# Moving two-operand adds of a state-space scan off the VectorE, onto accumulating DMAs and ScalarE

**Trace summary.** The page is one execution under the profiler, slowest core; times in us unless marked ns, Lnnn a source line. Parts: engine busy times, 40 slices in busy tenths (PEclk is TensorE's granted clock), DMA queues, the critical chain, the costliest instruction groups (busy, mean ns, idle before and its releaser), DMA issues.

```text
span 4494.3 us, 66672 instructions; the slowest of 8 cores (4473.6 to 4494.3 us)
## 1 busy us (share of the span) xinstructions
PE 3859.9 (86%) x18048; PEld 1733.7 (39%) x18048; DVE 4092.8 (91%) x2233; ACT 3079.9 (69%) x7205; POOL 3723.2 (83%) x2286
## 2 busy tenths in 40 slices
PE   2777776599999999899989999988989899998988
PEld 1223332244443444344434344434444344443433
DVE  2999898699999999999999999999998999989997
ACT  3888777777657776577755665487765876666654
POOL 1888776688888889888898888888898888988897
PEclk8898988899999999999999999999999999999999
DMA  5788999977898779887789778987798878887787
GB/s 192 251 266 248 265 270 274 281 191 194 196 236 211 182 190 218 219 204 188 192 227 223 187 193 203 234 203 185 194 223 211 207 184 192 213 210 168 165 178 178
DMA packets 389027, 948.88 MB, mean 211 GB/s; under 512 B 105360, under 2 KB 105520, under 8 KB 355376
## 3 DMA queue, kind: packets, MB, share of 16 engines
q1 hardware_dynamic: 320400, 614.85, 42.9%
q0 software_dynamic: 66816, 327.19, 39.4%
q10 hardware_dynamic: 1440, 2.58, 0.2%
HBM read 533.16 MB, written 117.70 MB: 145 GB/s over the span
## 4 chain that ended last, share of the span: by engine, by line
DVE 43%; issue 20%; DMA 17%; ACT 7%; PE 5%; POOL 4%; SPq 1%; DVEq 1%; ACTq 0%; POOLq 0%
DVE ps_h L659 31%; DMA acc<-w_t 10%; DVE xq L684 9%; PE ps_f L430 4%; POOL Bu L768 2%; ACT ps_h L585 2%; DMA wr<-scr_w 2%; DMA ld<-w 1%; DVE w_t L676 1%; ACT Bu L599 1%; DVE acc L691 1%; DVE acc L676 1%; ACT wr L567 1%; ACT hid L617 1%; DMA osc_sb<-osc 1%
## 5 line engine op out<-in xcount | busy, mean ns | idle before, releaser
L768 POOL TENSOR_TENSOR Bu<-u,bct 128x1022 f32<-128x1022 f32 (+1 forms) x1024 | 2312.8, 2263 | 650.4 <-DVE ps_h L659 650.1
L659 DVE TENSOR_TENSOR_SCAN ps_h<-ps_h,Bu 128x1024 f32<-128x1024 f32 x1024 | 2343.7, 2289 | 126.5 <-ACT Bu L599 60.5
L430 PE MATMUL ps_f<-xn,wr 128*128 128x512 bf16 x8192 | 1879.6, 389 | 264.4 <-ACT wr L567 128.1
L430 PE MATMUL ps_f<-hid,wr 128*128 128x512 bf16 x8192 | 1874.0, 390 | 247.9 <-ACT wr L567 147.6
L585 ACT ACTIVATE ps_h<-delta,negA 128x511 f32<-128x511 f32 x2048 | 1329.8, 681 | 410.7 <-DVE w_t L676 260.8
L430 PEld LDWEIGHTS ps_f<-xn,wr 128*128 128x128 fp8e4 x8192 | 805.2, 100 | 1302.1 <-issue 427.4
L430 PEld LDWEIGHTS ps_f<-hid,wr 128*128 128x128 fp8e4 x8192 | 810.4, 100 | 1273.9 <-issue 384.6
L676 DVE TENSOR_TENSOR w_t<-ps_h,bct 128x1024 f32<-128x1024 f32 x768 | 940.7, 1225 | 164.7 <-DMA acc<-w_t 88.4
L576 ACT COPY st<-ps_h 128x2 f32<-128x2 f32 x768 | 118.9, 155 | 708.3 <-DVE w_t L676 494.2
L599 ACT ACTIVATE Bu<-bct,dA,u 128x1 f32<-128x1 bf16 x1536 | 508.3, 378 | 0.0
L684 DVE SCALAR_TENSOR_TENSOR xq<-xc,dpar_sb,xq 128x512 f32<-128x512 bf16 x128 | 485.7, 3794 | 0.2 <-DMA xq<-xt 0.2
(11 more groups left out here) (68 smaller groups left out, 1617.1 us busy)
## 6 DMA issues: line engine op xcount, KB each, us to landing
acc<-w_t POOLq DMA_DIRECT2D x224, 1024.0 KB, 8.2
wr<-scr_w SPq DMA_DIRECT2D x896, 256.0 KB, 5.0
ld<-w SPq DMA_DIRECT2D x129, 512.0 KB, 8.8
acc<-w_t POOLq DMA_DIRECT2D x112, 512.0 KB, 5.6
ld<-x SPq DMA_DIRECT2D x98, 512.0 KB, 5.0
hid<-w SPq DMA_DIRECT2D x64, 512.0 KB, 6.8
scr_w<-wr SPq DMA_DIRECT2D x128, 256.0 KB, 9.3
xq<-xt SPq DMA_DIRECT2D x128, 256.0 KB, 4.3
```

Of the source, the lines that this page charges most:

```text
L430: ins = pe.matmul(ps_f[:, b * 512:(b + 1) * 512], wslot(m)[:, i * 128:(i + 1) * 128], rhs, start=(i == 0 and (j < NJ or q == 0)), stop=(i ...
L659: dve.tensor_tensor_scan(bank, bank, Bu[:, b * 1024:(b + 1) * 1024], 0.0, ALU.mult, ALU.add).then_inc(s_scan, 1)
L768: pool.tensor_tensor(by_state(Bu[:, b * 1024:(b + 1) * 1024])[:, :, t0:TT], uslot(s)[:, t0:TT].unsqueeze(1).to_broadcast([128, 2, TT - t0] ...
```

**Timings so far.**

| | us |
|---|---|
| median of 3 runs | 4496.26 (4494.11 to 4789.3) |
| the profiled execution | 4495.34, span of its slowest core 4494.3 |
| DVE busy | 4092.8 (91%) |
| PE busy | 3859.9 (86%) |
| POOL busy | 3723.2 (83%) |
| ACT busy | 3079.9 (69%) |
| DMA queue of SyncE (hardware) | 614.85 MB, 42.9% of 16 engines |
| DMA queue of GpSimd (software) | 327.19 MB, 39.4% of 16 engines |

**Reference program.**

```
xn = layernorm(x)
# scan branch: R = 128, N = 16 states per channel
delta = softplus(delta_r @ W_dt + b_dt);  A = -exp(A_log)
dA = exp(delta * A);  Bu = delta * B * xn
h_t = dA_t * h_(t-1) + Bu_t;  y_t = sum_n h_t[n] * C_t[n]
attn = y + xn * D_param
# feed-forward branch, weights by their sign, hidden size 8192
ffn = (relu(xn @ sign(up).T * up_scale) @ sign(down).T) * down_scale * output_scale
out = x + attn + ffn          # x: 16 x 2048 x 2048, f32
```

**Patch.**

- `D * xn` is written into `xq` (now three slots) by ACT, and x is added onto it by a DMA from DRAM that POOL issues. Before, SyncE loaded x into `xq` and DVE added `D * xn`.
- In tile 0, pairs 2 to 4 multiply in their PSUM bank and are added from there onto `acc` by DVE; POOL adds pairs 5 to 7 and folds. The end column that carries the state is copied by DVE for those pairs.
- From tile 1 on the last group (1024 KB) is added whole onto `acc` by a DMA, and the fold of `acc` is a DMA too (512 KB). Before, POOL folded the group first (512 KB were added) and folded `acc`.
- The first column of `Bu` is made for a whole step at a time by ACT (`q0`) and POOL, and put into place by ACT with one two-column copy for each pair instead of two activations.

```diff
@@ ScalarE
+                        act.activation(q0[:, b + lo:b + hi],
+                                       bct[:, 0:N * TT].rearrange("p (n t) -> p n t", n=N)[
+                                           :, lo:hi, 0], AF.Identity,
+                                       scale=uslot(s)[:, 0:1]).then_inc(s_q0, 1)
...
-                        for e in range(2):
-                            n = 2 * j + e
-                            o = P % LB * 1024 + e * TT
-                            act.activation(Bu[:, o:o + 1], bct[:, n * TT:n * TT + 1], AF.Identity,
-                                           scale=uslot(s)[:, 0:1],
-                                           bias=dA0[:, (s % 2) * N + n:(s % 2) * N + n + 1]
-                                           ).then_inc(s_put, 1)
+                        f = (s % 2) * N + 2 * j
+                        act.copy(by_state(Bu[:, P % LB * 1024:(P % LB + 1) * 1024])[:, :, 0],
+                                 dA0[:, f:f + 2]).then_inc(s_put, 1)
+
+                s, o = divmod(h + 10, 32)
+                if o == 0 and 0 <= s < STEPS:
...
+                    act.activation(tslot(s), xslot(s), AF.Identity,
+                                   scale=dpar_sb[:, c:c + 1]).then_inc(s_dx, 1)
@@ VectorE
+                    if in_bank(P):
...
+                        dve.tensor_copy(st[:, col:col + 2],
+                                        by_state(bank)[:, :, TT - 1]).then_inc(s_st0, 1)
+                        dve.wait_ge(s_st0, n)
+                        dve.tensor_tensor(to, bank, of_c, ALU.mult).then_inc(s_prod, 1)
+                        dve.wait_ge(s_prod, n)
+                        dve.wait_ge(s_w, P - 1)
+                        dve.tensor_tensor(half, bank, half, ALU.add).then_inc(s_w, 1)
...
-                    dve.scalar_tensor_tensor(tslot(s), xslot(s), dpar_sb[:, c:c + 1], tslot(s),
-                                             ALU.mult, ALU.add).then_inc(s_t, 1)
-
-                s, o = divmod(h - 33, 32)
-                if o == 0 and 0 <= s < NDC:
-                    dve.wait_ge(s_w, 8 * s + 8)
-                    dve.wait_ge(s_padd, 4 * s + 4)
-                    dve.tensor_tensor(aslot(s), aslot(s), gslot(s, 2), ALU.add).then_inc(s_acc0, 1)
-                    dve.wait_ge(s_acc0, 2 * s + 1)
-                    a = aslot(s)
-                    dve.tensor_tensor(a[:, 0:1024], a[:, 0:1024], a[:, 1024:2048],
-                                      ALU.add).then_inc(s_acc0, 1)
@@ GpSimd
+                        pool.tensor_tensor(dA0[:, b + lo:b + hi], dA0[:, b + lo:b + hi],
+                                           q0[:, b + lo:b + hi], ALU.add).then_inc(s_first, 1)
...
+                s, o = divmod(h + 6, 32)
+                if o == 0 and 0 <= s < STEPS:
+                    pool.wait_ge(s_dx, s + 1)
+                    pool.dma_start(tslot(s), rows_of(xt_d, s),
+                                   accum_op=ALU.add).then_inc(s_xt[s % 3], 16)
...
-                s, o = divmod(h - 29, 32)
+                s, o = divmod(h - 37, 32)
+                if o == 0 and 0 <= s < NDC:
+                    a = aslot(s)
+                    pool.wait_ge(s_padd, 3 * s + 3)
+                    pool.tensor_tensor(a[:, 0:1024], a[:, 0:1024], a[:, 1024:2048],
+                                       ALU.add).then_inc(s_fold, 1)
                 if o == 0 and NDC <= s < STEPS:
-                    g = gslot(s, 2)
                     pool.wait_ge(s_w, 8 * s + 8)
-                    pool.tensor_tensor(g[:, 0:1024], g[:, 0:1024], g[:, 1024:2048],
-                                       ALU.add).then_inc(s_padd, 1)
-                s, o = divmod(h - 37, 32)
-                if o == 0 and NDC <= s < STEPS:
-                    pool.wait_ge(s_padd, 4 * NDC + s - NDC + 1)
                     pool.wait_ge(s_dadd[1], 16 * (s - NDC + 1))
-                    pool.dma_start(aslot(s)[:, 0:1024], gslot(s, 2)[:, 0:1024],
-                                   accum_op=ALU.add).then_inc(s_dadd[2], 16)
-                s, o = divmod(h - 49, 32)
+                    pool.dma_start(aslot(s), gslot(s, 2), accum_op=ALU.add).then_inc(s_dadd[2], 16)
+                s, o = divmod(h - 46, 32)
                 if o == 0 and NDC <= s < STEPS:
                     a = aslot(s)
                     pool.wait_ge(s_dadd[2], 16 * (s - NDC + 1))
-                    pool.tensor_tensor(a[:, 0:1024], a[:, 0:1024], a[:, 1024:2048],
-                                       ALU.add).then_inc(s_half, 1)
+                    pool.dma_start(a[:, 0:1024], a[:, 1024:2048],
+                                   accum_op=ALU.add).then_inc(s_dfold, 16)
@@ SyncE
-                s, o = divmod(h - 8, 32)
-                if o == 0 and 0 <= s < STEPS:
-                    if s >= 2:
-                        sp.wait_ge(s_ys[s % 2], 16 * (s // 2))
-                    sp.dma_start(tslot(s), rows_of(xt_d, s)).then_inc(s_xt[s % 2], 16)
```

More of the change, by code:

```diff
@@ L125, in carries @@
     return k % SEQ != SEQ - 1
-def carry_no(P):
-    k = P // 128
-    return 128 * (k - k // SEQ) + P % 128 + 1
 def carried_steps(s):
@@ L137, in carried_steps, with in_bank, st_no, first_no @@
     return NDC * (k - k // SEQ - 1) + s % NDC + 1
+def in_bank(P):
+    return P < NDC * PPS and P % PPS in (2, 3, 4)
+def st_no(P):
+    k = P // 128
+    n = 128 * (k - k // SEQ) + P % 128 + 1
+    return n - sum(in_bank(i) for i in range(min(P + 1, NDC * PPS)))
+def first_no(s, n):
+    q = carried_steps(s)
+    before = (q - 1) + (q - 1 + NDC - 1) // NDC
+    return before + 1 + (n >= N // 2 and s % NDC == 0)
 def build_nc():
@@ L187, in build_nc @@
         xnt = sb("xnt", [128, 2 * 512], BF16)
-        xq = sb("xq", [128, 2 * TT], F32)
+        xq = sb("xq", [128, 3 * TT], F32)
         zf = sb("zf", [128, 2 * TT], F32)
         dA0 = sb("dA0", [128, 2 * N], F32)
+        q0 = sb("q0", [128, 2 * N], F32)
         wr = sb("wr", [128, NWR * 2048], FP8)
@@ L244, in build_nc @@
         s_bct = [sem(f"s_bct{i}") for i in range(6)]
-        s_xt = [sem("s_xt0"), sem("s_xt1")]
-        s_ys = [sem("s_ys0"), sem("s_ys1")]
+        s_xt = [sem("s_xt0"), sem("s_xt1"), sem("s_xt2")]
+        s_ys = [sem("s_ys0"), sem("s_ys1"), sem("s_ys2")]
         s_os = [sem("s_os0"), sem("s_os1")]
         s_dadd = [sem(f"s_dadd{i}") for i in range(3)]
+        s_dfold = sem("s_dfold")
         s_xT, s_prj, s_dmm, s_mm = sem("s_xT"), sem("s_prj"), sem("s_dmm"), sem("s_mm")
@@ L260, in build_nc @@
         s_sum0, s_ev0, s_bc0 = sem("s_sum0"), sem("s_ev0"), sem("s_bc0")
-        s_scan, s_w, s_acc0 = sem("s_scan"), sem("s_w"), sem("s_acc0")
-        s_t, s_f = sem("s_t"), sem("s_f")
+        s_scan, s_w, s_prod = sem("s_scan"), sem("s_w"), sem("s_prod")
+        s_st0 = sem("s_st0")
+        s_f = sem("s_f")
+        s_q0, s_dx, s_first = sem("s_q0"), sem("s_dx"), sem("s_first")
         s_wcast, s_lnsum, s_lnvar, s_lnnmr = (sem("s_wcast"), sem("s_lnsum"), sem("s_lnvar"),
                                               sem("s_lnnmr"))
-        s_u, s_Bu, s_padd, s_half = sem("s_u"), sem("s_Bu"), sem("s_padd"), sem("s_half")
+        s_u, s_Bu, s_padd, s_fold = sem("s_u"), sem("s_Bu"), sem("s_padd"), sem("s_fold")
         s_cp, s_y1, s_y = sem("s_cp"), sem("s_y1"), sem("s_y")
@@ L284, in tslot @@
         def tslot(s):
-            return xq[:, (s % 2) * TT:(s % 2 + 1) * TT]
+            return xq[:, (s % 3) * TT:(s % 3 + 1) * TT]
         def zslot(s):
@@ L312, in group_free @@
             if s < NDC:
-                return (s_padd, 4 * s + 2 * i + 2) if i < 2 else (s_acc0, 2 * s + 1)
+                return s_padd, 3 * s + 2 * i - 1
             return s_dadd[i], 16 * (s - NDC + 1)
@@ L568, in scalar_program @@
                                        saturate=False).then_inc(s_sg, 1)
+                for back, half in ((14, 0), (-2, 1)):
+                    s, o = divmod(h + back, 32)
+                    if o == 0 and 0 <= s < STEPS and s // NDC % SEQ:
+                        k, c = divmod(s, NDC)
+                        if half and c:
+                            continue
+                        lo, hi = (half * N // 2, (half + 1) * N // 2) if c == 0 else (0, N)
+                        act.wait_ge(s_u, s + 1)
+                        if c == 0:
+                            act.wait_ge(s_bct[2 * half], 16 * (k + 1))
+                        b = (s % 2) * N
+                        act.activation(q0[:, b + lo:b + hi],
+                                       bct[:, 0:N * TT].rearrange("p (n t) -> p n t", n=N)[
+                                           :, lo:hi, 0], AF.Identity,
+                                       scale=uslot(s)[:, 0:1]).then_inc(s_q0, 1)
                 P, o = divmod(h + 5, 4)
@@ L573, in scalar_program @@
                         act.wait_ge(s_w, P - 1)
-                    if P >= 2 and carries((P - 2) // 128):
+                    if P >= 2 and carries((P - 2) // 128) and not in_bank(P - 2):
                         col = 2 * (P - 2) % (NDC * N)
```

(103 more changed lines are left out.)

**Effect.** Change in run time: +4.1%.

The changed kernel takes 4679.31 us (median of 3 runs, 4676.76 to 4680.96) against 4496.26 us: a ratio of 1.0409, with an interval of 1.0379 to 1.0439. It is slower. Some runs, of the kernel before and of each experiment, were slower with a die at a lower TensorE clock: the times given for the experiments are those of the other runs, and where such a run was the profiled one, the rows are of a core on its other die.

What follows compares the result with a forecast made beforehand. The prediction took DMA as the new bound: 3726 us plus 112 x 6.3 and some 10 in tile 0, about 4440 us, at 97% busy 4580; tile 0 gives back some 30, so 4550 us, range 4330 to 4740.

Steps and rivals of the forecast that it cites:

- the side: Whole kernel: 4550 us, slower than before; chances slower 0.40, within 2% 0.33, faster 0.27.
- The xq add and its 485.7 us leave DVE: DVE: the add into xq goes, 4.1 us a step, 485.7 us in all.
- Then nothing on the engines needs the 33 us of a step: Engines after the change: DVE needs 28.5 us a step, PE near 30, POOL and ACT get lighter.
- The 28.5 us named for DVE: DVE's work in a step once the xq add has left it: 28.5 us.
- The new DMA work: 6.3 us more a step, 4440 us in all: All 16 DMA engines, from tile 1: 7.1 - 0.8 = 6.3 us more a step, about 4440 us over the whole.
- DMA would be the new bound, 97% busy, and the time 4580 us: Whole kernel: DMA sets the time but is never full; at 97% busy, 4580 us.
- POOL waits in order for each of the four chained transfers: POOL's order: it waits for each of four chained accumulating transfers, which land later; no separate size given.
- Tile 0 gives back 30 us: Tile 0, with no such group transfers: gains some 30 us, bringing 4580 to 4550.
- The other side: at 4.4 us per MB some 4250 us: Software queue: if packets shrink to 4.4 us per MB, DMA falls below 4000 us, PE and latency bind; about 4250 us.

**Why the prediction was right about the side and wrong about the size.**

The main cause of the measured outcome is POOL standing in its fixed order at two landings. From tile 1 on it issues the last group's add, goes on for nine places (32 of them make a step) and waits for it, issues the fold and waits again seven places later; in the trace it reaches the two waits 7.5 and 7.0 us after the issues, and the landings take 10.5 and 9.6 us. It stood there 757 us (412 + 345), against 10 us for such waits before. With only the places of the fold, of POOL's two adds behind it and of the store moved later, the same bytes and the same DMAs, those waits were 105.5 us and the kernel took 0.9942 of the time before instead of 1.0409: 0.047, or 210 us of 4496 (195 us between the times themselves, 4679 and 4484). The second cause is the bytes, which hide behind the first: with both folds back on POOL the kernel took 0.9496, so the order with the later places still gives away 0.045 against it, with its DMA engines 96.0% busy over the span, where the kernel with the folds on POOL had them 90%. That bytes cost once the early waits are gone shows by itself too: without those waits, leaving out the 512 KB of adding DMA a step gained 0.020.

From the kernel before, in ratios: the rest of the change -0.050; both folds as DMAs, in an order that fits them better, +0.045; the order that doesn't fit, +0.047. These are differences of measured ratios, so that they end at the measured +0.041 (but for rounding) is no further proof. The first ratio is the least certain (0.9391 to 0.9601), and with it how the first two share theirs.

Point by point:

- *The xq add and its 485.7 us leave DVE.* Right: DVE is busy 483.9 us less, tile 0's changes included.
- *Then nothing on the engines needs the 33 us of a step.* Right: with both folds back on POOL the rest of the change gives 0.9496, though POOL was then busy for 90% of the span. The 28.5 us named for DVE are a little high: 476.6 us of 500 are 31.5 us of a 33.1 us step, and without the 4.1 us of the add 27.5; in the changed kernel 3608.9 us of 4678.3 are 27.0 us of a 35.0 us step.
- *The new DMA work: 6.3 us more a step, 4440 us in all.* Right in kind, a little too large: 91.7% of 4678.3 us are 4290 us. The software queue took 5.14 us per MB (52.5% of 4678.3 us over 478.20 MB), not the 5.4 of before. So the DMA work was put 150 us too high.
- *DMA would be the new bound, 97% busy, and the time 4580 us.* This is the step that failed. A bound sets the time only if nothing keeps it idle, and the DMA engines were 91.7% busy in the changed kernel, where POOL stood 757 us at the two landings. With the DMA time that was measured, 97% busy is 4420 us, below the time before; that is what the kernel took when the fold was replaced by an add of the same size that nobody waited for at once (4394 to 4420 us, 97.4% busy; the fold's part of the sum is left out there). The other 260 us or so are not DMA time.
- *POOL waits in order for each of the four chained transfers.* Right as a mechanism, but it had no term in the sum, which is the other half of the failed step. It needed one: the last group is issued at place 37 and awaited at 46, a stretch of 9.3 us at 33.1 us a step, and the kernel before showed 8.2 us for a landing and 9.0 us in the chain, at a DMA share of 0.83. The fold had seven places, 7.2 us, and 5.6 us for its size. Both were within a microsecond or two of their landings, and the prediction itself said that such transfers would land later. Places times their mean length were even too kind: POOL came to the two waits after 7.5 and 7.0 us.
- *Tile 0 gives back 30 us.* Too much: the second group add of the first step after tile 0 is issued at 746.9 us, before at 754.4 us, 7.5 us earlier.
- *The other side: at 4.4 us per MB some 4250 us.* The packets didn't get that cheap: 5.14 us per MB.

The errors partly cancel. The overrated DMA work put the forecast some 150 us too high; the overrated tile 0 (22 us) and the missing price of the waits, 195 to 210 us when measured by moving them, put it too low. The forecast of 4550 us had the right sign and less than a third of the size (54 us against 183). That it came even this near is partly luck: with the DMA work that was measured, the same sum gives about 4390 us (4290 / 0.97 less 30), a kernel faster than before.

The Trainium skill states the rule that was broken, in "DMA: Bandwidth & Descriptors", section "Rules for kernel authors": issue the DMA early, compute, and wait on its semaphore late. The runs agree: later places for the same waits took 1.0409 to 0.9942. The Trainium skill says on the same page, in "Anatomy of one DMA — SWDGE (gpsimd) path", that a wait happens on the issuing sequencer and not in the DMA engine; the trace shows it as POOL's 4.62 us before an issue of 0.86 us, with `u` and `Bu` standing behind it.

**What to carry to other kernels.**

Before a computation is turned into a DMA inside a fixed order of work, write two budgets: the DMA time over all engines (here some 4300 us, against a kernel of 4496), and for every wait the time that the order leaves against the landing time under the new load, not the old one. Places times their mean length overstate what the order leaves (9.8 and 7.7 us here, where the trace had 7.5 and 7.0), so leave a margin. An engine that issues DMAs and also makes operands should not reach a wait before its transfer has landed; if it shows waits for DMA at nearly every step, move the waits later before anything else is changed. And when two engines trade work for bytes, look at what the kernel does with the waits removed: only that tells whether the bytes are already the bound.

**What the runs showed of the hardware.**

- DMA time (share times span) is a quantity of work that holds over kernels with the same bytes on the same queues: 4290, 4296 and 4298 us in three kernels that took 4678, 4410 and 4477 us. It is not the bytes alone: with more and smaller packets for the same bytes it was 4342 us (100.4% of 4324.6 us), and the kernel with both folds on POOL had 3807 us (89.7% of 4244.5 us), the kernel before 3721 us (82.8% of 4494.3 us), at 948.87 and 948.88 MB. The share can be driven to 0.98 to 1.00 over windows of 600 us.
- An add from SBUF onto SBUF by DMA is dear. The software queue, 86% of whose bytes in the changed kernel are such adds (411 of 478 MB), needs 5.1 to 5.4 us of all 16 engines per MB in these kernels, the hardware queue of the changed kernel 3.1 us per MB (38.7% of 4678.3 us over 581.29 MB). Taking away 58.7 MB of adding DMA took 276 us of the software queue's time, 4.7 us per MB (56.4% of 4410.2 us less 51.2% of 4318.3 us).
- A 512 KB add can take as long to land as a 1024 KB one: the fold took 9.6 us, the 512 KB add of the kernel before 5.6 us. In the order of the changed kernel the next step's first group (10.9 us to its landing) is issued at place 45 and the fold at 46. With the fold at place 49, four places behind that group, it still took 9.6 us; the 512 KB add of a constant that took the fold's place, issued at 53, took 6.4 us. That the large neighbour in flight is the reason fits these, but was not tried by itself.
- DVE's add with both operands in SBUF took 3794 ns for 512 columns before. In tile 0 of the changed kernel its add of 1024 columns with one operand in PSUM took 1225 ns. The Trainium skill, "SBUF — State Buffer", section "Who interferes with whom", says that a DVE operation with both inputs in SBUF contends with GpSimd's reads, and the two rows are in line with it. They differ in operation and columns as well, and no run here has DVE's old add with POOL idle. The old add's length varied widely, from 743 to 9577 ns for the same instruction.

```profile
L684 DVE SCALAR_TENSOR_TENSOR xq<-xc,dpar_sb,xq 128x512 f32<-128x512 bf16 x128 | 485.7, 3794 | 0.2 <-DMA xq<-xt 0.2
L727 DVE TENSOR_TENSOR acc<-ps_h,acc 128x1024 f32<-128x1024 f32 x48 | 58.8, 1225 | 9.0 <-DVE ps_h L724 9.0
```
